# Attention outputs computed feature-major: values as the array's weights, probabilities on the moving side, row sums by a product with ones

### What is the reference?

```python
x = x + xattn(layernorm(x), ctx, mask)     # A: softmax over 256 context rows
x = x + linear_attn(layernorm(x))          # B: features elu(.)+1, 64 a head
x = x + ffn(layernorm(x))                  # C: x + causal attention, then top-2 of 8 experts

# A, C: out = softmax(q k^T) v, per head
# B:    attn = q_proj @ (k_proj^T v);  z = 1 / (q_proj @ k_sum + 1e-8);  out = attn * z
```

### What was edited?

The values become the array's weights and the probabilities move, so the output has the features on the partitions and the tokens along the columns, as the projection wants it. Values are laid out in 32 columns of which half are zero, so that two heads share 32 output partitions. The sums come from a product with a tile of ones, and stand on all 16 partitions of a head. The transposes and their copies are gone. The steps of the three stages are spread over the turns in another way and ordered anew on every engine.

```diff
-            def a_attend(n, c, j):
+            def a_attend(n, c, k):
...
-                for h2 in range(2):
-                    head = 8 * c + 2 * j + h2
+                if k < 2:
+                    b, at = k, (2 * c + k) * SQ
+                    for h2 in range(2):
+                        for kh in range(2):
+                            for j in range(4):
+                                m = pe.matmul(o[32 * j:32 * j + 32, at:at + SQ],
+                                              vS[:, b, kh * NP_ + 4 * c + j, 2 * h2:2 * h2 + 2, :].rearrange("p g d -> p (g d)"),
+                                              pT[:, c, 2 * b + kh, j, h2 * SQ:(h2 + 1) * SQ],
+                                              start=c == k == h2 == kh == 0, stop=False)
+                else:
+                    h2, at = k - 2, D + c * P
                     for kh in range(2):
-                        for b in range(2):
-                            m = pe.matmul(o[SQ * b:SQ * b + SQ, head * HW:(head + WIDE) * HW],
-                                          pT[:, c, 2 * b + kh, j, h2 * SQ:(h2 + 1) * SQ],
-                                          vS[:, b, kh, head:head + WIDE, :].rearrange("p h w -> p (h w)"),
-                                          start=kh == 0, stop=kh == 1)
-                if j == 3:
+                        for j in range(4):
+                            m = pe.matmul(o[32 * j:32 * j + 32, at:at + P],
+                                          ones_p[:, 2 * h2:2 * h2 + 2, :].rearrange("p g d -> p (g d)"),
+                                          pT[:, c, kh:4:2, j, h2 * SQ:(h2 + 1) * SQ], start=False,
+                                          stop=c == 1 and k == 3 and kh == 1)
+                if k == 3:
                     m.then_inc(*pe_["A"].tick(f"PV{c}"))
-            def a_out_t(n):
-                transposed(n, "A", "aT", atA, "nm")
...
             def a_out(n):
                 dve.wait_ge(*pe_["A"].done("PV1", n))
-                o = bank("A.PV0")[:, 0:NH * HW].rearrange("p (h w) -> p h w", w=HW)
-                dve.reciprocal(recA[:, :], o[:, :, HD]).then_inc(*dve_["A"].tick("rc"))
+                dve.wait_ge(*pe_["A"].done("w", n, 1))
+                dve.sem_inc(wait_taken, 1)
+                o = bank("A.PV0")
+                dve.reciprocal(recA[:, :], o[:, D:2 * D]).then_inc(*dve_["A"].tick("rc"))
                 after("A", "rc", n)
-                dve.tensor_tensor(atA[:, :].rearrange("p (h d) -> p h d", d=HD), o[:, :, 0:HD],
-                                  recA[:, :].unsqueeze(2).to_broadcast([P, NH, HD]), ALU.mult).then_inc(*dve_["A"].tick("nm"))
+                dve.tensor_tensor(aTA[:, :, :].rearrange("p c t -> p (c t)"), o[:, 0:D], recA[:, :],
+                                  ALU.mult).then_inc(*dve_["A"].tick("nm"))
...
             def b_attend(n, k):
...
-                for p in (2 * k, 2 * k + 1):
...
+                s, c = k // 2, k % 2
+                for b in range(2):
+                    at = s * D + c * P + b * SQ
+                    for j in range(4):
+                        m = pe.matmul(bank("B.ao")[32 * j:32 * j + 32, at:at + SQ], kvs[:, b, 2 * (4 * c + j) + s, :],
+                                      qpS[j // 2][:, 2 * c + j % 2, b * SQ:b * SQ + SQ], start=k == b == 0,
+                                      stop=k == 3 and b == 1)
...
             def c_attend(n, k):
...
+                if k < 2:
+                    for h2 in range(2):
+                        for j in range(4):
+                            for b in range(2):
+                                t = slice(SQ * b, SQ * b + SQ)
+                                m = pe.matmul(bank("C.PV", b)[32 * j:32 * j + 32, c * SQ:(c + 1) * SQ],
+                                              v3S[t, 4 * c + j, 2 * h2:2 * h2 + 2, :].rearrange("p g d -> p (g d)"),
+                                              pT3[t, j, c, h2 * SQ:(h2 + 1) * SQ], start=k == h2 == 0, stop=False)
+                else:
+                    for j in range(4):
+                        for b in range(2):
+                            t = slice(SQ * b, SQ * b + SQ)
+                            m = pe.matmul(bank("C.PV", b)[32 * j:32 * j + 32, P:2 * P],
+                                          ones_p[t, 2 * h2:2 * h2 + 2, :].rearrange("p g d -> p (g d)"),
+                                          pT3[t, j, :, h2 * SQ:(h2 + 1) * SQ], start=False, stop=k == 3)
...
-            def b_kv(n):
-                act.wait_ge(*pe_["B"].done("kv", n))
-                act.activation(kvs[:, :, 0:NP_, :].rearrange("p b k d -> p b (k d)"), both("B.kv")[:, :, 0:NP_ * HW],
-                               ACT.Copy).then_inc(*act_["B"].tick("kv"))
+            def b_kv(n, h2):
+
+                f = slice(64 * h2, 64 * h2 + 64)
+                if h2 == 0:
+                    act.wait_ge(*pe_["B"].done("kv", n))
+                act.activation(kvs[f, :, :, h2 * HD:(h2 + 1) * HD],
+                               both("B.kv")[f, :, 0:NP_ * 2 * HD].rearrange("p b (x d) -> p b x d", d=HD),
+                               ACT.Copy).then_inc(*act_["B"].tick(f"kv{h2}"))
```

More of the change, by code:

```diff
@@ L36 @@
 FAR = 2.0 ** 100
-HW = HD + 1
-WIDE = 3
 BEHIND = {"A": 0, "B": 1, "C": 2}
-FIRST = {"A": -1, "B": 0, "C": 1}
-LAST = 3
+FIRST = {"A": -1, "B": 1, "C": 2}
+LAST = 5
 PE_STEPS = {
     "A": {
-        -1: ["xT", "q", "k0", "S0", "v0", "mT0"],
-        0: ["k1", "v1", "S1", "ST0", "au0", "mT1", "ST1", "au1", "PV0", "PV1", "aT", "w"],
+        0: ["xT", "k0", "q", "S0", "v0", "k1", "mT0", "v1", "S1", "ST0", "au0", "mT1"],
+        1: ["ST1", "au1", "PV0", "PV1", "w"],
     },
     "B": {
-        0: ["xT", "qk", "kp", "v", "qp", "kv", "ao", "aT", "w"],
+        0: ["xT", "qk", "kp", "v", "qp", "kv", "ao"],
+        1: ["w"],
     },
     "C": {
-        -1: ["xT", "qk"],
-        0: ["S", "mT", "v", "ST", "PV", "aT", "w", "xT4"],
-        1: ["rt", "rk"],
+        0: ["xT", "qk", "S", "mT", "v", "ST"],
+        1: ["PV", "w", "xT4", "rt", "rk"],
     },
@@ L66 @@
     "A": {
-        -1: ["xT"],
-        0: ["k0", "v0", "k1", "v1", "ex00", "ex01", "ex02", "ex03", "ex10", "ex11", "ex12"],
-        1: ["ex13", "aT"],
+        0: ["xT", "k0", "v0", "k1", "v1"],
+        1: ["ex00", "ex01", "ex02", "ex03", "ex10", "ex11", "ex12", "ex13"],
     },
     "B": {
-        0: ["xT", "qk", "ek0", "v", "ek1", "eq0", "eq1", "kv", "aT"],
+        0: ["xT", "qk", "ek0", "ek1", "v", "eq0", "eq1"],
+        1: ["kv0", "kv1"],
     },
     "C": {
-        0: ["xT", "qk", "mT", "v", "e0", "e1", "aT"],
+        0: ["xT", "qk", "mT", "v", "e0", "e1"],
         1: ["xT4", "eg"],
@@ L81 @@
     "A": {
-        -1: ["bn", "ag", "ve", "xn", "qB", "mx0a", "mx0b"],
-        0: ["me0", "mx1a", "mx1b", "me1", "rc", "nm"],
-        1: ["x1"],
+        -1: ["bn", "ag", "ve", "xn"],
+        0: ["qB", "mx0a", "mx0b", "me0", "mx1a", "mx1b", "me1"],
+        1: ["rc", "nm", "x1"],
     },
     "B": {
-        0: ["bn", "ag", "ve", "xn", "kf0", "kf1", "qf0", "qf1", "den", "rc", "nm", "x2"],
+        0: ["bn", "ag", "ve", "xn", "kf0", "kf1", "qf0", "qf1", "den", "rc", "nm"],
+        1: ["x2"],
     },
     "C": {
[L90 to L93, removed]
+        0: ["bn", "ag", "ve", "xn", "qB", "mx", "h", "rc", "nm"],
+        1: ["x3", "bn4", "ag4", "ve4", "xn4", "top", "dl", "ix", "oh", "rk", "over", "new", "cum", "skip", "ahead",
+            "hop", "hopped", "picked", "pages", "pos", "unused", "g1", "g2", "gate"],
     },
@@ L98 @@
     "A": {
-        -1: ["rs", "mr", "mc"],
-        0: ["xb"],
+        0: ["rs", "mr", "mc", "xb"],
     },
     "B": {
-        -1: ["rs"],
-        0: ["tk0", "tk1", "tq0", "tq1", "xb"],
+        0: ["rs", "xb", "tk0", "tk1"],
+        1: ["tq0", "tq1"],
     },
     "C": {
-        -1: ["rs"],
-        0: ["xc", "sum", "rs4", "cp"],
-        1: ["tag", "next"],
+        0: ["rs", "xc"],
+        1: ["rs4", "cp", "sum"],
+        2: ["tag", "next"],
     },
@@ L218, in build @@
         ones_b = sb("ones_b", [P, P], BF16)
+        ones_p = sb("ones_p", [P, 4, HD])
         earlier = sb("earlier", [P, E, E])
@@ L295, in build @@
         xs = [sb(f"xs{v}", [P, XW]) for v in range(ESLOTS)]
-        xTe = [sb(f"xTe{v}", [P, C, P]) for v in range(ESLOTS)]
+        xTe = [kT[:, :, :, :].rearrange("p c b k -> p (c b k)")[:, v * D:(v + 1) * D].rearrange("p (c t) -> p c t", c=C)
+               for v in range(ESLOTS)]
         pTf = pT[:, :, :, :, :].rearrange("p c k j t -> p (c k j t)")
@@ L299, in build @@
         hTe = [pTf[:, (ESLOTS + v) * FF:(ESLOTS + v + 1) * FF].rearrange("p (f t) -> p f t", f=FB) for v in range(ESLOTS)]
-        ye = [sb(f"ye{v}", [P, D]) for v in range(ESLOTS)]
+        ye = [ctxs[:, :, :, :].rearrange("p c b k -> p (c b k)")[:, v * D:(v + 1) * D] for v in range(ESLOTS)]
         where = [sb(f"where{v}", [P, 1], U32) for v in range(ESLOTS)]
@@ L457, in turn @@
                 A, B_, C_ = steps_at(n)
+                A(a_load_mask)
```

(170 more changed lines are left out.)

105 lines of the change are left out of this document (32 added, 73 removed), and 1 row of the table EMPTIED.

### Where does the old version spend its time?

The page is one execution under the profiler, slowest core; times in us unless marked ns, Lnnn a source line. Parts: engine busy times, 40 slices in busy tenths (PEclk is TensorE's granted clock), DMA queues, the critical chain, the costliest instruction groups (busy, mean ns, idle before and its releaser), DMA issues.

```text
span 1890.1 us, 60353 instructions
## 1 busy us (share of the span) xinstructions
PE 1708.1 (90%) x22999; PEld 1286.8 (68%) x22999; DVE 846.9 (45%) x2567; ACT 621.4 (33%) x1205; POOL 629.6 (33%) x926
## 2 busy tenths in 40 slices
PE   4479999999999999999999999999998679988895
PEld 2357777777777777777777777777777446656553
DVE  2244555555545555555555545554554312222221
ACT  1123333333333333333333333333333123333331
POOL 2152333334333333333333333333333223323333
PEclk9679999999999999999999999999999589999997
DMA  8500000100000000001000000000000023333331
GB/s 291 201 16 20 26 24 29 32 24 24 26 26 24 24 28 24 24 24 38 24 24 24 29 24 24 24 28 24 24 23 11 18 43 59 53 56 53 53 51 19
DMA packets 65457, 75.97 MB, mean 40 GB/s; under 512 B 10220, under 2 KB 62316, under 8 KB 64876
## 3 DMA queue, kind: packets, MB, share of 16 engines
q1 hardware_dynamic: 44160, 38.16, 6.9%
q0 software_dynamic: 13440, 16.93, 5.2%
q10 hardware_dynamic: 7820, 20.35, 2.9%
HBM read 54.30 MB, written 31.74 MB: 46 GB/s over the span
## 4 chain that ended last, share of the span: by engine, by line
PE 64%; issue 16%; DMA 10%; DVE 4%; POOL 3%; ACT 2%; POOLq 0%; SPq 0%; DVEq 0%; ACTq 0%
DMA out<-ye,where 9%; PE R L759 8%; PE R L688 5%; PE G L732 4%; PE R L671 4%; PE G L742 4%; PE R L918 4%; PE R L779 3%; PE R L678 3%; PE R L1034 3%; PE R L665 3%; PE R L1048 3%; PE R L838 2%; PE R L700 2%; PE R L808 2%
## 5 line engine op out<-in xcount | busy, mean ns | idle before, releaser
L547 POOL TENSOR_SCALAR eb<-eb 128x512 f32<-128x512 f32 x128 | 188.7, 1487 | 346.9 <-ACT eb L1143 346.8
L759 PEld LDWEIGHTS R<-vS,pT 128*64 128x64 f32 x4096 | 142.1, 139 | 115.7 <-issue 112.1
L626 POOL DMA_INDIRECT out<-ye,where x72 | 112.1, 1557 | 255.4 <-issue 227.5
L759 PE MATMUL R<-vS,pT 128*64 128x51 f32 x4096 | 173.9, 229 | 22.4 <-issue 21.3
L1122 ACT ACTIVATE pT<-G,mask_col 128x512 f32<-128x512 f32 x256 | 158.4, 687 | 77.1 <-PE G L742 77.1
L1311 DVE TENSOR_REDUCE nmA<-G 128x4 f32<-128x1024 f32 x128 | 150.8, 1220 | 62.0 <-PE G L714 62.0
L1034 PE MATMUL R<-W,xTe 128*128 x288 | 141.0, 624 | 12.7 <-ACT xTe L1222 9.9
L1048 PE MATMUL R<-W,pT 128*128 x576 | 132.0, 382 | 9.8 <-DVE pT L1511 9.8
L678 PE MATMUL R<-ctxs,Wk 128*128 128x512 f32 x256 | 137.5, 622 | 0.0
L688 PE MATMUL R<-Wv,ctxs 128*128 128x256 f32 x512 | 136.4, 390 | 0.0
L1301 DVE TENSOR_SCALAR qB<-R,bqT,hmask 128x128 f32<-128x128 f32 x128 | 43.7, 404 | 204.0 <-PE R L700 204.0
(11 more groups left out here) (212 smaller groups left out, 3210.7 us busy)
## 6 DMA issues: line engine op xcount, KB each, us to landing
ctxs<-in_ctx SPq DMA_DIRECT2D x64, 256.0 KB, 2.9
sorted_rows<-in_empty_row ACTq DMA_DIRECT2D x1, 9360.0 KB
xs<-sorted_rows SPq DMA_DIRECT2D x72, 130.0 KB, 2.1
W<-in_L_ffn_w ACTq DMA_DIRECT2D x2, 4096.0 KB, 52.1
x_in<-in_x SPq DMA_DIRECT2D x32, 128.0 KB, 2.6
out<-result SPq DMA_DIRECT2D x32, 128.0 KB, 1.7
mask_u<-in_mask_BxS_bf SPq DMA_DIRECT2D x32, 64.0 KB, 2.9
out<-ye,where POOLq DMA_INDIRECT x72, 3.8
```

The costliest lines, as they stand in the source:

```text
L547: pool.tensor_scalar(eb[r][:, :], eb[r][:, :], 1.0, None, ALU.min).then_inc(*pool_["B"].tick(f"t{w}{r}"))
L626: pool.indirect_dma_start(out, bass.IndirectOffsetOnAxis(ap=where[v][:, 0:1], axis=0), ye[v][:, :], None, bounds_check=B * SQ - 1, oob_is_ ...
L759: m = pe.matmul(o[SQ * b:SQ * b + SQ, head * HW:(head + WIDE) * HW], pT[:, c, 2 * b + kh, j, h2 * SQ:(h2 + 1) * SQ], vS[:, b, kh, head:hea ...
```

### What were the times without the change?

| | |
|---|---|
| timed runs | 1895.96 us median of 3 (1894.38 to 1896.67) |
| the profiled execution | 1892.39 us, span 1890.1 us |
| TensorE, matmul busy | 1708.1 us, 90% |
| TensorE, weight loads busy | 1286.8 us, 68% (beside the matmuls) |
| VectorE busy | 846.9 us, 45% |
| ScalarE busy | 621.4 us, 33% |
| GpSimd busy | 629.6 us, 33% |
| products with the values, A (line 759) | 4096 instructions, mean 229 ns each |
| products with the values, C (line 918) | 2048 instructions, mean 227 ns |
| products with the states, B (line 838) | 2048 instructions, mean 230 ns |

### What happened to the run time?

The kernel now needs 9.4% more time.

The changed kernel takes 2071.78 us (median of 4 runs, 2057.57 to 2085.17) against 1895.17 us before: a ratio of 1.0939, 95% interval 1.0861 to 1.1018. It is 177 us slower. The profiled execution took 2070.42 us, its span is 2068.6 us.

What follows compares the result with a forecast made beforehand. TensorE was taken to bound the loop, at 43.43 us a turn. Savings of 2.3 us less 1.1 of waits gave 1.2 us a turn, 38 us over 32 turns: predicted 1857 us, range 1800 to 1900.

Steps and rivals of the forecast that it cites:

- the sum: TensorE's loop: 2.3 us a turn saved less 1.1 of waits, so 1.2 us a turn, 38 us over 32 turns.
- The gain of the products and the missing transposes: TensorE's loop: fewer transposes and faster products with values and sums save 2.3 us a turn together.
- The transposes: TensorE's loop: three pairs of transposes go, about 0.37 us each, 1.1 us a turn.
- A's products: Stage A on TensorE: 4.9 us becomes 2.6 for values and 1.7 for sums, 0.6 us less a turn.
- C's products: Stage C on TensorE: 64 instructions at about 2.4 us become 96 at 1.8 us, 0.6 us less a turn.
- B's products: Stage B on TensorE: its time stays about level.
- The reciprocals: VectorE, three times a turn: each grows from 16 to 256 columns, from 0.25 us to an estimated 1.7 us.
- The waits of the projections of A and B: TensorE, projections directly after normalization: 0.4 to 0.8 us of wait at each, 1.1 us a turn.
- The way to the other side that the prediction named: VectorE reaches the three long reciprocals late, TensorE waits 3.2 us a turn, 1925 us; slower by over 0.2% had chance 0.19.

### Why was the prediction wrong?

**The main cause.** TensorE's loop became too long in code. One turn had about 1434 recorded instructions and has 1604; in the loop of the kernel before no code was loaded, in the changed one 16 KB packets of it come in throughout, and at every second jump back TensorE stands still for some 4 us (4.12 us in the turn shown) with no semaphore to wait for. With TensorE's turns written out, so that there is no jump back, the changed kernel took 1941.1 us instead of 2071.8: 131 us of the 177. With another edit, the loop kept and the sums of stage A taken in 16 products of 256 columns instead of 32 of 128, the turn has 1540 instructions, no code is loaded in the loop, and the kernel takes 1921.0 us: 151 us less, of which an estimate of 14 is the cheaper sums themselves (a turn at the full clock took 43.60 us with 16 products and 44.03 with 32). And the kernel before, with two turns in one iteration and nothing else changed, went from 1892.6 to 1964.7 us.

The Trainium skill ("Advanced Engine Details and Errata", section "ISA Cache") states an instruction cache of 128 KB on TensorE, in lines of 16 KB or 256 instructions. The packets agree (2.49 MB in 152, so 16 KB). The size does not, as a rule for when a loop is kept: by the page's 256 instructions in 16 KB, the 1604 instructions are an estimate of 100 KB and were loaded anew, the 1540 an estimate of 96 KB and were not. The measurement decides: a loop that would fit by the stated size was loaded anew. How the place of the body in the code bears on this was not varied.

**How 4 us become 14 in two turns.** The two turns shown took 102.56 us in the changed kernel, and two take about 88.8 with the shorter loop (twice 44.4). The waits for code are 5.1 us of these 13.8: 4.12 and 0.50 at one jump back, 0.47 just ahead of the next. Most of the rest is the clock (the cheaper sums are 0.9 of it). With the shorter loop it falls in most turns too, from just ahead of B's and C's narrow products, for about 3.6 us of a turn (an estimate from the granted 0.96 of 44.4 us). With the wait in that stretch it stays at half for some 24 us, and what runs there takes up to twice as long. In the pair of turns shown the clock had fallen before the wait came, so there the wait did not start the fall, but with it the low stretch lasted 24 us instead of 3.6. In the kernel before, which had no such falls in its usual turn, two turns to an iteration brought them, and in the turn shown the fall came after the wait of 2.13 us. The Trainium skill ("TensorE: Matmul & The Clock Gate", section "HAM oscillation — how this bites in real kernels") describes a clock that goes back to half when bursts of products are parted by waits. The fall behind the 2.13 us wait agrees with it; the fall ahead of the 4.12 us wait is not explained by that wait. The granted clock from 400 to 1300 us was 0.88 with the long loop, 0.96 with the shorter one and 1.00 before.

**The step that failed** is the sum: "2.3 less 1.1 is 1.2 us a turn, 38 us over 32 turns". It reckoned with TensorE's work and VectorE's answers at the full clock, and took for granted that the instructions themselves arrive. The prediction counted them (128 and 64 in A where there were 128, 96 in C where there were 64) but saw only their time. The chain of reasons had no term for code or for the clock, and the range of 1800 to 1900 us none either: the wait at the jump back, 4.12 us in the turn shown, and the low clock around it stood at nothing. The sum would not have come out without them either. With the shorter loop a turn at the full clock took 43.60 us against 43.43 before: not 1.2 us less but 0.2 more, for the two terms that follow were both mis-sized. The fall of the clock in the usual turn (44.40 against 43.60 us) adds 0.8 us. These two, 1.0 us a turn, come to an estimate of 32 us over 32 turns, near the 27 us by which the kernel with the shorter loop is still slower than the kernel before.

**The gain of the products and the missing transposes, forecast as 2.3 us a turn, was 1.4.** With the shorter loop and the division left out, a turn at the full clock takes 42.00 us against 43.43. The transposes, forecast at 1.1 us, went as said (1.0 us a turn by their starts in the trace before). A's products were to bring 0.6 us. Those with the values were as fast as estimated (32 instructions in 0.58 us, 18 ns each, for an estimate of 20), but the sums took 36 ns (16 in 0.57 us) for an estimate of 27; with the sums in 16 products A came to 4.4 us where it had been 4.8. C's products took 1.7 us (0.39 and 0.57 for the values, twice 0.38 for the sums) for an estimate of 1.8, but the 0.6 us forecast for them did not reach the turn. B's products, which were to stay level, run in between, on 32 columns now, and took it up: the stretch of both took 3.4 us of a turn before (904.79 to 908.48, less 0.26 for a transpose) and 3.4 us after (468.56 to 471.98 in the turn of 42.00 us). Two of the prediction's readings were of lengths and not of paces: by the starts 16 of C's instructions went by in 0.61 us (905.83 to 906.44) and not 0.67, and the 2.4 us given for 64 goes with 0.61 only; the 32 on pieces of 32x64 took 0.62 us (941.87 to 942.49) and not 0.69, so 19 ns each and not 22.

Part of the 1.4 us goes back in the falls of the clock: over the whole kernel, without the division, 13 us are left (1878.1 against 1890.8, ratio 0.9933, 0.9913 to 0.9954). What brings the clock down there, the narrow products or the short waits of 0.5 and 0.25 us ahead of them, was not separated. The waits alone do not decide it: both stand in the turn of 43.60 us too, in which the clock did not fall.

**The reciprocals: the length was right, the cost too small.** One over 256 columns was forecast at 1.7 us and took 1.75. The waits of the projections of A and B were forecast at 0.4 to 0.8 us each and were 0.88 and 0.18 in a turn at the full clock of the changed kernel; that they add up to the forecast 1.1 us is luck, one above the range and one below it. The cost was more than these waits: with the shorter loop a turn at the full clock took 43.60 us with the reciprocals and 42.00 without, 1.6 us. Where 1.1 us a turn, 35 us, was forecast, replacing the three reciprocals by a multiplication by 1 (the division is left out) saved 43 us with the shorter loop and 53 us with the turns written out.

**The way to the other side that the prediction named**, VectorE late by 3.2 us a turn, did not happen. The loss came from a side that it did not name.

The account in one line: 177 us slower = 151 that the shorter loop takes back (some 137 for the loop's length, which includes the clock around its waits, and some 14 for A's sums in 32 products instead of 16), + 43 for the reciprocals, less 13 that the products and the missing transposes bring net of the falls of the clock, less 4 by which the kernel before itself differed from one measurement to the other (1895.2 and 1890.8 us).

### What carries over to other kernels?

A change that splits products into more and smaller ones also makes the loop's code longer, and a loop that was kept can fall out of what the engine keeps. Compare the packets of the code-loading queue inside the loop before and after: here there were none in the loops that were kept and 81 from 400 to 1300 us in the one that was not, and a wait ended by nothing ("issue") at the loop's first step was the sign of it. Then look for the same work in fewer instructions; here 64 fewer of 1604 took 151 us off, most of it the loop's.

### What did the runs show of the hardware?

- A loop body of 1540 recorded instructions on TensorE was kept, one of 1604 was not. Between the two kernels lie 151 us, some 137 of them (an estimate) the loop's. Lengths in between were not tried.
- Loading code was nearly free where it ran straight on: with the turns written out, 123 packets came in from 400 to 1300 us and TensorE waited 3.5 us for them. The wait at the jump back was not covered: 4.12 us in the changed kernel, 2.13 us in the kernel before with two turns to an iteration.
- With the body of 1604 the long wait came at every second jump back (9 in 18 turns). Why every second one was not found out.
- A reciprocal on VectorE took 0.16 us on one column, 0.25 on 16 and 1.75 on 256, about 6 ns a column ((1.75 - 0.16) / 255), while a multiplication over 256 columns took 0.42 us. Sums spread over the partitions of a head for the sake of the layout make the division 16 times as wide.
